# A decoder layer on one core: the running expert count added later, the first half of the weighted sum put ahead of a pair of transposes

### Which function is being tuned?

```python
x = x + attn(layernorm(x), Wq, bq, Wk, bk, Wv, bv, Wo, bo)
x = x + xattn(layernorm(x), ctx, pos, pos, Wq, Wkv, Wout, bout)   # softmax(q k^T) v, 32 heads of 8
xt = layernorm(x)
scores = softmax(xt @ gate_w.T)                  # 16 experts in 4 groups
masked = scores where the group is among the best 2, else 0
w, eidx = top_k(masked, 4);  w = w / w.sum()
out = sum over e of cw[:, e] * (swiglu(xt @ up_w[e].T) @ down_w[e].T)
out = out + swiglu(xt @ shared_up.T) @ shared_down.T
x = x + out
```

### Which lines change?

In VectorE's order, the add to `macc` leaves the end of the pass. It stands in the next pass behind the expert groups, and it reads `self32`, the float32 form of `sel`. The first two steps of the slots move behind the gate's shift (`lsh`). In TensorE's order, `av(0)`, the first half of the weighted sum, goes ahead of xn2's transposes.

```diff
@@ VectorE, step(n)
                         dve.reduce_max(mx1[r, :], B5[r, r], AX.X).then_inc(S["mx1_done"], 1)
-                if live(4):
-                    slots_products(n - 4)
                 if live(0):
                     dve.wait_ge(S["mx1_done"], 2 * a + 2)
                     dve.tensor_scalar(nmx1[:], mx1[:], -ASCALE, None, ALU.mult).then_inc(S["nmx1_done"], 1)
...
                     dve.reduce_max(lmx[:], B6[:, 0:E], AX.X).then_inc(S["lmx_done"], 1)
-                if live(4):
-                    slots_sums(n - 4)
                 if live(3):
                     dve.wait_ge(S["lmx_done"], d + 1)
                     dve.tensor_scalar(lsh[:], B6[:, 0:E], lmx[:], None, ALU.subtract).then_inc(S["lsh_done"], 1)
                 if live(4):
+                    slots_products(n - 4)
+                    slots_sums(n - 4)
                     slots_whole(n - 4)
...
                     ln_step4(0, n + 1, xn1, "xn1_done")
+                if live(4):
+                    dve.wait_ge(S["pre_done"], n - 3)
+                    dve.tensor_tensor(macc[:], macc[:], self32[:], op=ALU.add).then_inc(S["macc_done"], 1)
                 if live(1):
                     dve.wait_ge(S["q_done"], b + 1)
                     rope(B6, qr, qs, b, "qs_done")
...
                     dve.tensor_tensor(slotE[:], B7[:, 0:E], base_e[:], op=ALU.add).then_inc(S["slotE_done"], 1)
-                    if d < T - 1:
-                        dve.tensor_tensor(macc[:], macc[:], sel[:], op=ALU.add).then_inc(S["macc_done"], 1)
@@ TensorE, step(n)
                     last.then_inc(S["gate_done"], 1)
+                if live(2):
+                    pe.wait_ge(S["prob_done"], 2 * c + 1)
+                    pe.wait_ge(S["vblk_ev"], 4 * c + 4)
+                    if live(0):
+                        pe.wait_ge(S["u_ev"], a + 1)
+                    else:
+                        pe.wait_ge(S["o2T_ev"], c)
+                    av(0)
                 if live(1):
...
                     transpose2(B6, xn2).then_inc(S["xn2Tp_done"], 1)
-                if live(2):
-                    pe.wait_ge(S["prob_done"], 2 * c + 1)
-                    pe.wait_ge(S["vblk_ev"], 4 * c + 4)
-                    if live(0):
-                        pe.wait_ge(S["u_ev"], a + 1)
-                    else:
-                        pe.wait_ge(S["o2T_ev"], c)
-                    av(0)
                 if drain(n, 2):
                     shared_up(INLOOP)
```

### Where does the old version spend its time?

How to read it: one execution, slowest core, us unless ns; L and a number is a source line. 1 busy time by engine, 2 the same in 40 slices (tenths; PEclk the granted TensorE clock), 3 DMA queues, 4 the chain that set the end, 5 groups by cost and what they waited for, 6 DMA issues and landing times.

```text
span 686.4 us, 17848 instructions
## 1 busy us (share of the span) xinstructions
PE 567.6 (83%) x6242; PEld 445.2 (65%) x6243; DVE 369.1 (54%) x1291; ACT 256.9 (37%) x725; POOL 273.3 (40%) x274
## 2 busy tenths in 40 slices
PE   2178988998898889888987867769999999999950
PEld 1156777777687778776766756546666666666730
DVE  5547868766876786688775654212233233223315
ACT  2444464435434543543324530222333333333310
POOL 1312253335225423524354213144555555555540
PEclk9999999988898898888887999988999999999985
DMA  9520122212211220222216101484665656656659
GB/s 274 163 78 10 57 89 72 74 35 89 63 56 63 85 61 35 88 65 81 78 64 184 35 9 58 120 140 84 100 96 98 107 95 100 100 99 97 102 73 340
DMA packets 57011, 63.78 MB, mean 93 GB/s; under 512 B 7792, under 2 KB 51056, under 8 KB 56816
## 3 DMA queue, kind: packets, MB, share of 16 engines
q1 hardware_dynamic: 42208, 42.50, 20.7%
q0 software_dynamic: 14448, 19.31, 17.5%
q10 hardware_dynamic: 288, 1.05, 0.4%
HBM read 34.61 MB, written 28.23 MB: 92 GB/s over the span
## 4 chain that ended last, share of the span: by engine, by line
PE 52%; DVE 25%; issue 7%; SPq 6%; DMA 5%; ACT 4%; POOL 1%; DVEq 0%; POOLq 0%
PE scores L1360 12%; PE scores L1369 12%; PE scores L1163 7%; PE bank L1085 6%; DVE mS L975 5%; PE bank L1224 4%; PE bank L1073 4%; DVE macc L969 3%; PE scores L1376 2%; DVE st L684 2%; DMA prob<-acc 1%; DMA gate_s<-in_gate 1%; SPq L375 1%; DVE lden L883 1%; DVE lden L881 1%
## 5 line engine op out<-in xcount | busy, mean ns | idle before, releaser
L1360 PE MATMUL scores<-up_s,xn1T 128*128 x316 | 107.8, 464 | 0.7 <-ACT xn1T L655 0.7
L461 POOL DMA_INDIRECT routed<-xrow,sloti x64 | 62.9, 983 | 73.6 <-DVE sloti L814 54.1
L1369 PE MATMUL scores<-down_s,xn2T 88*128 x316 | 90.0, 408 | 2.4 <-DVE cosT L1041 1.9
L486 POOL DMA_INDIRECT acc<-cosT,sinT x40 | 62.4, 1559 | 71.5 <-DVE cosT L1041 62.7
L448 POOL TENSOR_TENSOR kT<-kr,ks 128x256 f32<-128x256 f32 x16 | 11.6, 726 | 176.2 <-DVE ks L982 176.2
L486 POOL DMA_INDIRECT acc<-cosT,probT x39 | 60.6, 1554 | 45.2 <-DVE cosT L1041 35.3
L1163 PE MATMUL scores<-xn3T_all,sup_s 128*128 128x128 f32 x384 | 63.8, 339 | 7.0 <-DVE prob L822 7.0
L1369 PEld LDWEIGHTS scores<-down_s,xn2T 88*128 88x128 f32 x316 | 54.5, 192 | 21.8 <-issue 15.7
L1163 PEld LDWEIGHTS scores<-xn3T_all,sup_s 128*128 128x128 f32 x384 | 60.5, 250 | 9.8 <-DVE prob L822 7.4
L1360 PEld LDWEIGHTS scores<-up_s,xn1T 128*128 128x128 f32 x316 | 54.2, 192 | 17.9 <-issue 1.4
L663 ACT ACTIVATE xn2T<-scores 88x256 f32<-88x256 f32 x79 | 30.0, 379 | 74.6 <-PE scores L1376 74.6
(11 more groups left out here) (211 smaller groups left out, 1176.0 us busy)
## 6 DMA issues: line engine op xcount, KB each, us to landing
up_s<-in_upw SPq DMA_DIRECT2D x16, 352.0 KB
sinT<-routed SPq DMA_DIRECT2D x40, 136.5 KB, 2.6
probT<-routed SPq DMA_DIRECT2D x39, 136.5 KB, 2.5
acc<-zeros SPq DMA_DIRECT2D x34, 128.0 KB
down_s<-in_downw SPq DMA_DIRECT2D x16, 176.0 KB
routed<-pad SPq DMA_DIRECT2D x17, 136.5 KB
xn3T_all<-acc SPq DMA_DIRECT2D x4, 512.0 KB, 6.2
out<-xres SPq DMA_DIRECT2D x4, 512.0 KB, 4.2
```

What stands on the lines that cost most here:

```text
L461: pool.indirect_dma_start(routed, bass.IndirectOffsetOnAxis(ap=sloti[:, k:k + 1], axis=0), xrow[:], None).then_inc(S["scattered"], 16)
L486: pool.indirect_dma_start(acc[k % 2], bass.IndirectOffsetOnAxis(ap=xg[k][:, D:D + 1].bitcast(I32), axis=0), y[k], None, compute_op=ALU.add ...
L1360: last = pe.matmul(SB[0][:, 0:2 * INTER], xgT[:, h * P:h * P + P], up_s[:, bass.ds(e, 1), h, :].rearrange("p a n -> p (a n)"), start=h == ...
L1369: last = pe.matmul(SB[1][:, 0:D], aT[:, h, :], down_s[:, bass.ds(e, 1), h, :].rearrange("p a n -> p (a n)"), start=h == 0, stop=h == 1)
```

### How fast was the old version?

| what | value |
|---|---|
| median of 3 runs | 687.73 us (686.44 to 690.26) |
| profiled execution, its own time | 688.27 us |
| its span | 686.4 us |
| mean granted clock of TensorE | 0.906 |
| PE busy | 567.6 us (83%) |
| DVE busy | 369.1 us (54%) |
| ACT busy | 256.9 us (37%) |
| POOL busy | 273.3 us (40%) |
| chain that ended last | PE 52%, DVE 25%, issue 7% |

### What did the forecast say?

The loop's chain was taken to run over DVE at the seam, idling PE and lowering its clock. Ten passes at 4.1 us (41) plus four at 1.5 (6) gave 47 us off 687.7, or 641; predicted 642 us, 626 to 664.

### What happened to the run time?

Run time went down by 7.1%.

| | before | changed |
|---|---|---|
| median | 688.34 us (686.44 to 690.26) | 639.62 us (637.06 to 641.85) |
| ratio, with its 95% interval | 1 | 0.929 (0.925 to 0.934) |
| span of the profiled execution | 686.4 us | 637.4 us |
| mean granted clock of TensorE | 0.906 | 0.944 |
| one pass with a shared product, at mid-loop | 23.87 us | 18.83 us |

In a later set of runs the changed kernel took 636.68 us, a ratio of 0.927 (0.925 to 0.930). The whole gain lies ahead of the first expert matmul: it comes 49.1 us earlier, and the span is 49.0 us shorter.

The account below looks back on a forecast made before the run.

Parts of the forecast that it names:

- The add's 1.43 us is a wait for POOL's operation: At the seam of two passes, DVE's 16-column add to macc waits for POOL's 1.89 us operation, ending with it.
- If the gap goes, the clock's fall goes: At the seam, closing PE's 2.10 us idle gap should also end its granted clock's fall to 0.80, then 0.50.
- 4.7 us saved in a pass with a shared product: Per loop pass: earlier start about 2.1 us, half sum 0.8, shared up product 1.8; 4.7 in all.
- The earlier start: At the seam, PE starts the half sum at about 231.8 us, saving about 2.1 us.
- 0.6 us of each pass given back: Moved add, possibly behind a POOL scatter, and DVE's expert choice, then the limit, take back about 0.6 us.
- Ten passes at 4.1 us and four at 1.5 us, 47 us: In the loop, ten passes with the shared product save 41 us, four without it 6: 47 us off 687.7.
- The way to end slower: the half sum ahead delays xn2's transposes: ACT's exponentials held, add still waiting for POOL: half a microsecond lost in 14 passes, 695 us; chance of slower 0.03.
- If the clock still falls, only the earlier start remains: 27 us, about 663 us: Upper side of the range: only PE's earlier start at the seam saves, about 27 us in 13 passes; near 663.

Follow-up runs that it names:

- the faster version: Changed kernel with passes 13 to 15 given shared products, two more behind the last slots, half sum in its old place in passes 2 and 3: 625.32 us.

### Why was the prediction right?

The changed kernel took 639.62 us; the forecast was 642 us, 46 us below the kernel before. The main cause, as the runs show it: at the seam of two passes, VectorE's work ahead of the gate's shift waited for POOL (the add to the count of selected experts took 1.43 us there, 0.17 us in its new place), TensorE idled 2.1 us, and behind that idle time its clock stood at 0.50, 1.2 of 2.4 GHz, through the half sum and into the shared up product. The change closes the gap, so the gap's length and the slow stretch behind it go together: a pass took 23.87 us before and 18.83 us after. Of these 5.0 us, 2.7 are the clock's, as the kernel before shows with the gap filled by useless matmuls (21.15 us a pass).

- **The add's 1.43 us is a wait for POOL's operation.** Right, though the forecast only read it from two ends that coincide. A like add of two SBUF tiles put at that place took 1.51 us in bf16 and 1.52 us in float32, and 0.16 us with one input in PSUM. The Trainium skill, page "SBUF — State Buffer", section "Who interferes with whom", says that VectorE shares its second pair of SBUF ports with GpSimd, that a VectorE instruction with two SBUF inputs takes the second through it and contends with a GpSimd instruction that reads SBUF, and that a reduction does not contend; the trace agrees, with 1.51 against 0.15 us.
- **If the gap goes, the clock's fall goes.** Right, and shown from both sides. With the gap of the kernel before filled by matmuls that nothing reads, and nothing else changed, the clock stayed at 1.00 at the seam, a pass took 21.15 us and the kernel 663.9 us. With TensorE held for 1.95 us in the changed kernel, the clock fell to 0.50 again in both passes read and the kernel took 675.4 us. The Trainium skill, page "TensorE: Matmul & The Clock Gate", section "HAM oscillation — how this bites in real kernels", tells of a kernel that falls back to the slow clock at each of its repeated waits of about 3 to 5 us; the trace agrees, with 0.50 behind the seam of one pass after another before the change, though the idle time here was shorter, 2.10 us, and there the measurement decides.
- **4.7 us saved in a pass with a shared product.** Slightly small: 5.04 us at mid-loop. The earlier start was forecast at 2.1 us, and TensorE's idle time in the pass fell by that (2.40 to 0.33 us); the half sum saved 0.76 us (1.86 to 1.10; forecast 0.8) and the shared product 1.84 us (4.52 to 2.68; forecast 1.8). Left out were xn2's transposes, which also ran at half clock: 0.66 us before, 0.37 us after.
- **0.6 us of each pass given back.** This step, that the moved add and VectorE's choice of experts would cost time in their new order, failed. The add ran in 0.17 us beside one of POOL's scatters, so it did not wait there. VectorE was done with the choice of expert groups and with the add before TensorE had its next product ready (VectorE waited 0.36 us for it), so it did not become the limit either: TensorE is busy for 18.50 of the pass's 18.83 us.
- **Ten passes at 4.1 us and four at 1.5 us, 47 us.** The sum was near, its parts were not, so its closeness is partly luck. The loop has nine passes with a shared product, not ten. Counted between the starts of POOL's one large operation in each pass, passes 6 to 12 saved 5.0 us each, 35.2 us; passes 4 and 5 saved 3.5 us each, 7.0 us; passes 13 to 15, which have no shared product, saved 8.3 us; passes 1 to 3 lost 2.0 us. Together 48.5 us of the 49.0 us by which the span is shorter.
- **The way to end slower: the half sum ahead delays xn2's transposes.** It happened, but only in passes 2 and 3, where the seam had no add yet and the transposes did not wait for one. They took 0.8 and 0.2 us longer (17.17 and 17.35 against 16.40 and 17.11 us), and with the half sum kept in its old place there they took 16.41 and 17.10 us. The rest of the 2.0 us lies in pass 1, whose order the change leaves alone and whose length ran from 13.1 to 14.4 us over all profiled kernels, 13.2 us in a second profile of the changed one.
- **If the clock still falls, only the earlier start remains: 27 us, about 663 us.** (27 us off 687.7 would be 661.) The change did not come to that, and no run had the earlier start of 2.1 us with the clock still falling. The add moved alone took 665.4 us, close to that bound by luck: the gate's shift came only 0.6 us earlier, its wait passed to the slots' product, which was the next VectorE operation with two SBUF inputs ahead of the gate's shift, TensorE still idled 1.58 us in the passes read, and the clock fell in some and not in others.

Of the 48.7 us, the two moves on VectorE together give 43.8 us (644.2 us without the half sum's move), the half sum's move alone 35 us (652.8 us): each closes enough of the gap (0.63 and 0.86 us of idle time are left) to keep the clock at 1.00, so they do not add up.

### What carries over to other kernels?

Price an idle gap on TensorE by its own length and by the slow matmuls behind it, which are read from the granted clock by stretch: here 2.1 us of idle time cost 5.0 us, and filling it with useless work or with other work that was ready recovered the clock alike. A small VectorE operation that takes ten times its usual time and ends with a GpSimd one is likely waiting for it; moving it handed the wait to the next operation of the kind (1.07 us), so look at the whole row of such operations: they can leave the stretch, or have an input in PSUM. Once the loop has no gap left, look where work that nobody waits for stands ahead of a chain: three shared products moved from the drain into loop passes that had none, and two more put behind the last tile's slots, gave 11.4 us more (625.3 us).

### What did the runs show of the hardware beyond that?

- One and the same gap has two outcomes. In the kernel with the add alone, TensorE idled 1.58 us; behind one such gap the clock stayed at 1.00, behind another it fell to 0.50, and the kernel's times ranged from 658.3 to 666.2 us. In the kernel with TensorE held for 1.95 us the clock fell behind both gaps read, but the shared product behind it took 4.64 us in one pass and 3.11 us in another. A gap of 0.63 us left it at 1.00 for the whole pass, and so did one of 0.86 us. What decides between the outcomes was not settled.
- VectorE operations on 128x16 tiles beside GpSimd's 1.9 us multiply: adds of two SBUF tiles, a bf16 copy and a float32 tensor_scalar from SBUF waited (1.51 us); an operation with an input in PSUM and a reduction from SBUF did not (0.16 and 0.15 us), nor did a tensor_scalar of one column (0.15 us). Beside GpSimd's scatter an add of two SBUF tiles took 0.17 us: it did not wait for that.
- In the faster version the first load of sorted rows, which waits for all scatters, was issued 7.7 us earlier than in the changed kernel run beside it (367.9 against 375.6 us). The experts began at the same time (382.3 and 382.2 us), and their stage became 7.9 us shorter (212.8 against 220.7 us from first to last up matmul), though nothing in it was changed. In the changed kernel the chain runs along SyncE's queue until past 401 us, well after the experts start; in the faster version it runs along TensorE from the first expert on. That the queue was the limit is read from the chain, and no run changed it by itself.
